# Eleven one-hot tables to ten in a recommendation tower, and layer 3 in three parts

### What does this kernel compute?

```python
e = stack([tbl_i[ids[:, i]] for i in range(26)], axis=1)      # 512 x 26 x 128, float32
combined = concatenate([dense[:, None, :], e], axis=1)        # 27 features of each sample
inter = einsum('bfd,bgd->bfg', combined, combined)
z = concatenate([dense, inter[:, iu, ju], dense], axis=1)     # 351 pairs, upper triangle
h = maximum(z @ W_top1 + b_top1, 0)                           # 607 -> 512
h = maximum(h @ W_top2 + b_top2, 0)                           # 512 -> 256
y = h @ W_top3                                                # 256 -> 1
```

### Which lines change?

`FIRST_TILE` now has ten entries: eight tables for all tiles, one from tile 1 (three tiles) and one from tile 2 (two tiles). The gathers are 18, 17, 16 and 16 a tile, 67 in all. Layer 3 is done in three parts: tiles 0 and 1 ahead of gram 3 into a free part of another bank, tile 2 between gram 3 and the pairs of tile 3, tile 3 at the end. The load of the first tile's ids is issued by ScalarE's queue instead of SyncE's.

```diff
-FIRST_TILE = [0] * 8 + [2] * 3
+FIRST_TILE = [0] * 8 + [1, 2]
...
+EARLY = 2
...
@@ PE_ORDER
-    ("hot", 9, 0), ("rows", 1, 4), ("hot", 9, 1),
-
-    ("gram", 1, 0), ("hot", 9, 2), ("gram", 1, 1), ("rows", 2, 0), ("gram", 1, 2), ("pairs", 0, 0), ("hot", 10, 0),
-    ("gram", 1, 3), ("layer1_open", 0, 0), ("layer1", 0, 0), ("layer1", 0, 1), ("rows", 2, 1), ("pairs", 1, 0), ("hot", 10, 1),
-    ("hot", 10, 2), ("layer2", 0, 0), ("layer2", 0, 1), ("rows", 2, 2), ("rows", 2, 3), ("layer1_open", 1, 0),
-    ("layer1", 1, 0),
+    ("rows", 1, 4), ("hot", 9, 0),
+
+    ("gram", 1, 0), ("hot", 9, 1), ("gram", 1, 1), ("rows", 2, 0), ("gram", 1, 2), ("pairs", 0, 0), ("hot", 9, 2),
+    ("gram", 1, 3), ("layer1_open", 0, 0), ("layer1", 0, 0), ("layer1", 0, 1), ("rows", 2, 1), ("pairs", 1, 0),
+    ("layer2", 0, 0), ("layer2", 0, 1), ("rows", 2, 2), ("rows", 2, 3), ("layer1_open", 1, 0), ("layer1", 1, 0),
...
     ("layer1", 2, 0), ("layer1", 2, 1), ("rows", 3, 3), ("layer1_dense", 3, 0), ("layer1_dense", 3, 1),
+    ("layer3_early", 0, 0),
 
     ("gram", 3, 0), ("gram", 3, 1), ("layer2", 2, 0), ("gram", 3, 2), ("gram", 3, 3), ("layer2", 2, 1),
-    ("layer1_dense", 3, 2), ("pairs", 3, 0), ("layer1_dense", 3, 3), ("pairs", 3, 1), ("layer1_pairs", 3, 0),
-    ("layer1_pairs", 3, 1), ("layer1_pairs", 3, 2), ("layer3_early", 0, 0), ("layer2", 3, 0), ("layer3", 3, 0),
+    ("layer1_dense", 3, 2), ("layer3", 2, 0), ("pairs", 3, 0), ("layer1_dense", 3, 3), ("pairs", 3, 1),
+    ("layer1_pairs", 3, 0), ("layer1_pairs", 3, 1), ("layer1_pairs", 3, 2), ("layer2", 3, 0), ("layer3", 3, 0),
...
@@ DVE_ORDER (its entries for table 10 go, as ScalarE's do)
-    ("square", 3, 0), ("square", 3, 1), ("layer1", 3, 0), ("layer3_early", 0, 0), ("layer2", 3, 1), ("layer3", 3, 0),
+    ("layer3_early", 0, 0), ("square", 3, 0), ("square", 3, 1), ("layer3", 2, 0), ("layer1", 3, 0), ("layer2", 3, 1),
+    ("layer3", 3, 0),
...
         def y_ps(t):
 
-            if t == LAST:
-                return gram_ps[0:1, 0:P]
-            return gram_ps[FEATURE_PAD * t:FEATURE_PAD * t + 1, GRAM_COLS // 2:GRAM_COLS // 2 + P]
+            if t < EARLY:
+                return act_ps[FEATURE_PAD * t:FEATURE_PAD * t + 1, (C1 // 2 + 1) * P:(C1 // 2 + 2) * P]
+            first = GRAM_COLS // 2 * (LAST - t)
+            return gram_ps[0:1, first:first + P]
...
-            sp.dma_start(index[:, 0, :], by_tile_ids[:, 0, :]).then_inc(ids_in[0], 16)
             send_ids(sp, 0)
...
                 elif name == "layer2" and t < LAST:
+                    if t == 2 and q == 0:
+
+                        pe.wait_ge(y_copied, EARLY)
...
                 elif name == "layer3_early":
 
-                    pe.wait_ge(square_turned, TILES)
-                    for early in range(LAST):
-                        for m in range(C2):
+                    pe.wait_ge(relu1_by_act, C1 // 2 * (EARLY + 1))
+                    for m in range(C2):
+                        for early in range(EARLY):
                             wait_relu2(early, m)
                     for m in range(C2):
-                        for early in range(LAST):
+                        for early in range(EARLY):
                             last = pe.matmul(y_ps(early), w3_sb[:, m:m + 1], hidden2[:, early, m, :],
                                              start=(m == 0), stop=(m == C2 - 1))
                     last.then_inc(layer3_ready, 1)
                 elif name == "layer3":
+
+                    pe.wait_ge(square_turned, TILES)
...
         @block.scalar
         def _(act):
+            act.dma_start(index[:, 0, :], by_tile_ids[:, 0, :]).then_inc(ids_in[0], 16)
...
                 elif name == "layer3_early":
                     dve.wait_ge(layer3_ready, 1)
-                    for early in range(LAST):
+                    for early in range(EARLY):
                         dve.tensor_copy(y_row(early), y_ps(early)).then_inc(y_copied, 1)
                 elif name == "layer3":
-                    dve.wait_ge(layer3_ready, 2)
+                    dve.wait_ge(layer3_ready, t - EARLY + 2)
```

More of the change, by code:

```diff
@@ L128 @@
     ("hot", 5, 0), ("rows", 1, 0), ("onehots", 7, 0), ("hot", 6, 0), ("rows", 1, 1), ("onehots", 8, 0),
-    ("hot", 7, 0), ("rows", 1, 2), ("onehots", 9, 0), ("rows", 1, 3), ("hot", 8, 0), ("onehots", 10, 0),
-    ("rows", 1, 4), ("hot", 9, 0), ("rows", 2, 0), ("pairs", 0, 0), ("layer1", 0, 0),
-    ("rows", 2, 1), ("pairs", 1, 0), ("hot", 10, 0), ("layer2", 0, 0), ("rows", 2, 2),
+    ("hot", 7, 0), ("rows", 1, 2), ("onehots", 9, 0), ("rows", 1, 3), ("hot", 8, 0), ("rows", 1, 4),
+    ("rows", 2, 0), ("pairs", 0, 0), ("hot", 9, 0), ("layer1", 0, 0), ("rows", 2, 1), ("pairs", 1, 0),
[1 row of a table added]
     ("rows", 2, 3), ("layer1", 1, 0), ("layer2", 1, 0), ("rows", 3, 0), ("layer2", 1, 1), ("rows", 3, 1),
@@ L140 @@
     ("onehots", 6, 0), ("split", 6, 0), ("onehots", 7, 0), ("split", 7, 0), ("w1_sum", 0, 0), ("onehots", 8, 0),
-    ("split", 8, 0), ("onehots", 9, 0), ("split", 9, 0), ("onehots", 10, 0), ("square", 0, 0), ("split", 10, 0),
+    ("split", 8, 0), ("onehots", 9, 0), ("split", 9, 0), ("square", 0, 0),
     ("square", 1, 0), ("layer1", 0, 0), ("layer2", 0, 1), ("layer1", 1, 0), ("square", 2, 0), ("layer1", 2, 0),
-    ("square", 3, 0), ("square", 3, 1), ("layer1", 3, 0), ("layer3_early", 0, 0), ("layer2", 3, 1), ("layer3", 3, 0),
+    ("layer3_early", 0, 0), ("square", 3, 0), ("square", 3, 1), ("layer3", 2, 0), ("layer1", 3, 0), ("layer2", 3, 1),
+    ("layer3", 3, 0),
 ]
@@ L196, in build_tower @@
         w3_sb = sbuf("w3_sb", [P, C2])
-        y_sb = sbuf("y_sb", [P, 2 * P])
+        y_sb = sbuf("y_sb", [P, 3 * P])
         hot_ps = [psum(f"hot_ps{i}") for i in range(2)]
@@ L316, in y_ps @@
         def y_ps(t):
-            if t == LAST:
-                return gram_ps[0:1, 0:P]
-            return gram_ps[FEATURE_PAD * t:FEATURE_PAD * t + 1, GRAM_COLS // 2:GRAM_COLS // 2 + P]
+            if t < EARLY:
+                return act_ps[FEATURE_PAD * t:FEATURE_PAD * t + 1, (C1 // 2 + 1) * P:(C1 // 2 + 2) * P]
+            first = GRAM_COLS // 2 * (LAST - t)
+            return gram_ps[0:1, first:first + P]
         def y_row(t):
-            at = 0 if t == LAST else FEATURE_PAD * t
-            return y_sb[at:at + 1, P * (t == LAST):P * (t == LAST) + P]
+            at = FEATURE_PAD * t if t < EARLY else 0
+            return y_sb[at:at + 1, P * max(0, t - EARLY + 1):P * max(1, t - EARLY + 2)]
         def wait_features(engine, t):
@@ L335, in send_ids @@
             sp.dma_start(ids_row[:, a:b, :].rearrange("p k b -> p (k b)"), own).then_inc(ids_row_in[g], 16)
+        by_tile_ids = ids.rearrange("(t p) f -> p t f", p=P)
         def table_source(k):
@@ L341, in _ @@
         def _(sp):
-            by_tile_ids = ids.rearrange("(t p) f -> p t f", p=P)
             def send_table(k):
                 sp.dma_start(raw_of(k), table_source(k)).then_inc(table_in[k], 16)
-            sp.dma_start(index[:, 0, :], by_tile_ids[:, 0, :]).then_inc(ids_in[0], 16)
             send_ids(sp, 0)
```

### Where does the old version spend its time?

One profiled execution on the slowest core, in us unless ns is written; L12 is line 12 of the kernel. 1 busy time (PEld: TensorE's weight loads), 2 busy tenths in 40 slices (PEclk: granted clock), 3 DMA queues, 4 the chain that ended last, 5 costly groups with the idle time before them and its releaser, 6 DMA issues.

```text
span 107.5 us, 3624 instructions
## 1 busy us (share of the span) xinstructions
PE 99.5 (93%) x1582; PEld 70.9 (66%) x1586; DVE 57.6 (54%) x120; ACT 55.5 (52%) x93; POOL 67.3 (63%) x75
## 2 busy tenths in 40 slices
PE   6699999999999999999989989999999889858992
PEld 6444454545455454547768768999998779747980
DVE  0699999997959397939245902421020601006052
ACT  5574989595957987756657131234502542112210
POOL 3777787887777777878777777777777771000000
DMA  1998868669899255553622222221122221000000
GB/s 37 295 343 341 224 267 251 242 202 337 237 359 279 82 113 189 110 183 49 242 56 55 55 49 55 73 55 49 49 55 55 58 69 26 6 0 6 0 1 0
DMA packets 6867, 13.85 MB, mean 129 GB/s; under 512 B 2369, under 2 KB 3141, under 8 KB 6852
## 3 DMA queue, kind: packets, MB, share of 16 engines
q1 hardware_dynamic: 4740, 9.30, 25.9%
q0 software_dynamic: 2112, 4.33, 15.5%
HBM read 13.62 MB, written 0.00 MB: 127 GB/s over the span
## 4 chain that ended last, share of the span: by engine, by line
POOL 57%; issue 20%; PE 14%; DMA 4%; DVE 2%; POOLq 1%; ACT 0%
POOL rows L399 57%; PE gram_ps L478 3%; DMA rows<-table,index 2%; PE dve_ps L425 2%; PE act_ps L425 2%; PE feat_ps L531 2%; DMA index<-ids 2%; PE hot_ps L425 1%; POOLq L161 1%; PE feat_ps L466 1%; DVE square L658 1%; PE act_ps L524 1%; PE feat_ps L487 1%; PE gram_ps L549 1%; PE gram_ps L543 1%
## 5 line engine op out<-in xcount | busy, mean ns | idle before, releaser
L399 POOL DMA_INDIRECT rows<-table,index x66 | 66.4, 1006 | 20.9 <-issue 19.8
L628 DVE TENSOR_SCALAR onehot<-ids_row,row_of 128x512 bf16<-128x512 int16 (+1 forms) x67 | 19.0, 354 | 11.6 <-PE hot_ps L457 9.0
L577 ACT ACTIVATE feat<-hot_ps 128x512 f32<-128x512 f32 (+1 forms) x11 | 11.6, 1055 | 14.0 <-PE hot_ps L457 14.0
L457 PE MATMUL hot_ps<-onehot,table_hot 128*128 128x512 bf16 (+1 forms) x86 | 18.0, 349 | 0.9 <-DVE onehot L628 0.8
L457 PE MATMUL hot_ps<-onehot,table_rest 128*128 128x512 bf16 (+1 forms) x87 | 18.2, 350 | 0.1
L457 PE MATMUL hot_ps<-onehot,table_low 128*128 128x512 bf16 (+1 forms) x87 | 18.2, 350 | 0.1
L478 PE MATMUL gram_ps<-feat 128*32 128x27 f32 x1024 | 13.6, 195 | 2.7 <-issue 2.6
L586 ACT ACTIVATE feat<-feat_ps 128x512 f32<-128x512 f32 (+2 forms) x18 | 11.9, 665 | 8.2 <-PE feat_ps L466 8.1
L478 PEld LDWEIGHTS gram_ps<-feat 128*32 128x32 f32 x1024 | 11.4, 109 | 5.9 <-issue 4.9
L567 ACT ACTIVATE distance<-ids_row,minus_row 128x512 f32<-128x512 int16 (+1 forms) x21 | 13.7, 652 | 2.6 <-DMA ids_row<-ids_hot 2.3
L457 PEld LDWEIGHTS hot_ps<-onehot,table_low 128*128 128x128 bf16 x88 | 8.4, 98 | 7.8
(11 more groups left out here) (53 smaller groups left out, 72.8 us busy)
## 6 DMA issues: line engine op xcount, KB each, us to landing
table_hot<-table_padded SPq DMA_DIRECT2D x10, 512.0 KB, 3.9
rows<-table,index POOLq DMA_INDIRECT x66, 3.1
w_pairs<-w_top_by_pair SPq DMA_DIRECT2D x1, 702.0 KB
table_hot<-table_padded SPq DMA_DIRECT2D x2, 256.0 KB, 3.2
ids_row<-ids_hot SPq DMA_DIRECT2D x1, 512.0 KB, 4.9
w_dense<-w_top_by_pair SPq DMA_DIRECT2D x1, 512.0 KB
w_sb<-w_top SPq DMA_DIRECT2D x1, 512.0 KB
ids_row<-ids_hot SPq DMA_DIRECT2D x1, 384.0 KB, 5.2
```

Of the source, the lines that this page charges most:

```text
L399: pool.indirect_dma_start(out=rows[:, row_slot[t] + gathers[t].index(i), :], out_offset=None, in_=tables[i], in_offset=bass.IndirectOffset ...
L457: last = pe.matmul(bank, words[:, D * c:D * (c + 1)], onehot_of(k, c), start=(limb == 0 and c == 0), stop=(limb == LIMBS - 1 and c == SMAL ...
L577: act.activation(feature_slot(1 + len(gathered) + late_first().index(k), FIRST_TILE[k]), by_tile(hot_bank(k)), ACT.Copy).then_inc(hot_copi ...
L628: dve.tensor_scalar(onehot_of(k, c), ids_of(k), row_of[:, c:c + 1], None, ALU.is_equal)\
```

### How fast was the old version?

| | us |
|---|---|
| median of 3 runs | 110.96 (110.35 to 111.3) |
| profiled execution, its own time | 109.32 |
| its span in the trace | 107.5 |
| TensorE busy | 99.5 (93%) |
| GpSimd busy | 67.3 (63%) |
| VectorE busy | 57.6 (54%) |
| ScalarE busy | 55.5 (52%) |
| chain that ended last: GpSimd / issue / TensorE / DMA | 57% / 20% / 14% / 4% |

### Did it help?

Slower: a run takes 3.7% more time than it did.

The changed kernel takes 114.72 us (median of 6 runs, 113.35 to 116.27) against 110.05 us for the kernel before (6 runs, 109.48 to 111.3); the ratio is 1.0367, 95% interval 1.0268 to 1.0466.

What follows compares the result with a forecast made beforehand. The prediction took GpSimd's gathers, one after another, to bound the kernel. Its terms, +1.1 +0.23 +0.05 -0.5 -0.3, summed to +0.6 us, for an expected 111.5 us, between 110.4 and 112.4.

Steps and rivals of the forecast that it cites:

- From there the transposes, ScalarE's copy, the gram products and the layers follow in series to the end: Behind the last gather's landing near 90.6 us: these steps run one after another, so a later landing delays the end.
- One more gather, +1.25 us less 0.15 of slack, +1.1: In GpSimd's chain: 67 gathers for 66, the added one ahead of the end, +1.25 us less about 0.15 slack.
- Fewer splits and less traffic would shorten the gathers, -0.3: Gathers average 0.06 us over 0.94; fewer splits and 512 KB less traffic perhaps take 0.3 us of that excess.
- The ids load on ScalarE's queue at zero: At the front: issuing the index load on another queue was held to cost or gain nothing.
- A fourth row in the last unit, +0.23: Behind the last gathers: one more transpose, about 0.11 us, and a ScalarE copy about 0.12 us longer.
- layer 3 products ahead of gram 3, +0.05: Four of six layer 3 products go into the 0.35 us gap ahead of gram 3, overfilling it by perhaps 0.05.
- Layer 3 out of the stretch behind layer 1 of tile 3, -0.5: At the tail: layer 3 of tiles 0 to 2 leaves this stretch, whose 12 records hold TensorE up to 0.61 us: -0.5.
- Products taken from TensorE buy nothing where the gathers decide: In the tables' products: 640 columns for 768 free TensorE some 1.3 us, with no gain where gathers decide.
- The rival of the prediction: TensorE paces the run; 1.3 us of products and 0.5 at the tail count: about 109.7 us; faster by over 1%: 0.10.

Runs made afterwards that it cites:

- c_ids_sp: The changed kernel with the first ids load issued by SyncE again, TensorE's program the same: 114.19 us, ratio 1.0365 to the kernel before.
- f_tables_nopad: The kernel before with the tables' change alone, layer 3 and ids load as before, no idle waits: 114.09 us, ratio 1.0304 to the kernel before.
- e_pad14: The changed kernel with 14 notes of idle waits (15 instructions) added to TensorE's program: 115.78 us, ratio 1.0307 to the kernel before.

### Why was the prediction wrong?

The main cause of the measured 3.7% is where TensorE's instructions stand. Its breaks stand whole multiples of 256 instructions apart (961 to 3265), and its program came in 12 packets of 16 KB, which are taken for blocks of 256. The change takes a table's products out, so that the wait for the last gathers stands 49 instructions earlier, in front of a block's edge instead of behind it. No packet started then between 84.41 us and 95.68, 0.86 us into the gram products of tile 3, where the kernel before had one at 88.22, 3.9 us ahead of them. TensorE stands still for 2.46 us where it stood for 1.24, and runs at half clock behind it (granted clock 0.65 between 98 and 102 us, against 1.0). Those gram products with the layer 2 work in them took 7.65 us in place of 5.05. With 30 idle instructions added and nothing else, the changed kernel took 111.8 us, 1.6% over the kernel before, and that stretch 4.74 us; with the tables changed alone it was 111.55 us (1.6% over) while idle instructions held the place, and 114.09 us (3.0% over) without them. How exactly a wait delays the fetch is inferred from seven kernels' packet times, not tested by itself.

In the profiled executions, which are 5.24 us apart, the other large part is the 2.44 us up to the last transposes: one more gather (1.25), a first gather 0.3 us later, and gathers that took 1.1 us longer in all, less 0.2 that TensorE had been behind.

Point by point, against the forecast of 111.5 us (110.4 to 112.4):

- "From there the transposes, ScalarE's copy, the gram products and the layers follow in series to the end" is the step that failed. It let the stretch behind the last gathers keep its length but for the pieces that were named. The gram products in it grew by 2.60 us. The stall of 1.24 us was in the trace before, with no engine or DMA to blame, and no term asked what set its length.
- One more gather, +1.25 us less 0.15 of slack, +1.1: borne out. With the tables changed alone the last gather started 1.37 us later and the last transposes 1.64 us later.
- Fewer splits and less traffic would shorten the gathers, -0.3: wrong. They spent 4.4 us over 0.94 each before (66.4 us for 66) and 5.4 us in the changed kernel (68.4 us for 67); the five other kernels with 67 gathers spent 4.2 to 5.5 us. Nothing shows a gain.
- The ids load on ScalarE's queue at zero: nearly. The first gather started at 3.1 to 3.5 us in the three kernels with it and at 2.7 to 2.9 us in the others, 0.3 us or somewhat more on the gathers' chain; with the load alone put back on SyncE the kernel took 114.19 us, within the spread of the changed one's runs.
- A fourth row in the last unit, +0.23, and layer 3 products ahead of gram 3, +0.05: 0.03 where TensorE was not waiting for the gathers (1.35 us against 1.32 from the last transposes to the gram products), 0.29 against the 0.28 forecast in the changed kernel, where it was and the early layer 3 products stood there too.
- Layer 3 out of the stretch behind layer 1 of tile 3, -0.5: mis-sized. The 0.54 us did go, but tile 2's product was put right behind its own layer 2, waits for ScalarE's relu there (0.61 us for 4 records), and holds up the pairs' transposes, which start at 104.4 us though VectorE's copy was done at 103.9. From the end of gram 3 to the last copy of y 0.09 us were left of the gain.
- Products taken from TensorE buy nothing where the gathers decide: right. More than that, TensorE then idled 2.6 us for the gathers at 87 us with the tables changed alone, and the layer 1 products behind it ran at half clock until 91 us (granted clock 0.50 from 87.7 us).
- The rival of the prediction, TensorE pacing the run and the time falling to 109.7 us, did not come.

The forecast of +0.6 us was made from a base of 110.96 us, the median of three runs; six runs put the base at 110.05. Even with the place of the instructions held the sum was short: 1.6% or 1.7 us, of which the gathers made 1.4, because the 0.5 for layer 3 and the 0.3 for shorter gathers did not come. The rest, 2.1% more, is the block's edge.

### What carries over to other kernels?

In gram 3 TensorE consumed instructions faster than they came in (10 ns for a weight load and its product, 256 instructions in 1.28 us, against 2.3 to 2.7 us from a packet's start to work going on), and a change ahead of it that removed 48 idle instructions moved the time from 1.6 to 3.0% over the kernel before. In a kernel with such a stretch, look in it for idle time put down to "issue", count instructions to it, and see what wait stands just in front of a block's edge. Before judging a change of schedule, time it with idle instructions that hold the hot stretch in its place; and if an edge falls badly, a few idle waits in a stage with slow products are a cheap repair (30 took the changed kernel from 114.72 to 111.8 us).

### What did the runs show of the hardware?

- The queue taken for TensorE's program had packets of 16 KB, 12 in the runs of 3,176 to 3,224 records, 13 in the one of 3,444. From the start of a packet in gram 3 to work going on were 2.3 to 2.7 us, of which the packet itself was 0.9 to 1.4.
- Where the wait for the last gathers stood behind the edge at 2497 (2510 to 2529), a packet started at 88.2 to 89.5 us, during layer 1; where it stood in front (2480 to 2495), none started until 0.7 to 1.2 us into the gram products. That a packet is asked for as the stream passes the edge in front of it is the author's inference from these times; no run tests it by itself. In the four kernels of the second kind TensorE's wait for ScalarE's copy, ahead of gram 3, ended at 94.58 us (after), 94.56 (c_ids_sp), 93.37 (f_tables_nopad) and 95.39 (e_pad14), and the packet started 1.10, 0.97, 1.12 and 1.39 us later; what sets that time is not shown.
- After the long breaks of 2.4 us in gram 3 the granted clock fell to half (0.5 in the traces) for 3.4 us, starting 0.2 to 0.8 us after work had gone on, in three of the four profiles, and for 6.8 us, starting 1.2 us after, in the fourth; after the breaks of 0.9 to 1.2 us it did not. In four kernels, beside idle times of 1.6 to 2.7 us that ended at 86.8 to 88.3 us, the same clock began at 86.6 to 87.9 us and held in layer 1 of tile 2 (3.4 us, 6.8 in e_pad14). Eight records of layer 2 took 1.51 to 2.00 us behind the breaks of those three in place of 1.09.
- Semaphore waits that are satisfied took TensorE's queue 51 ns each and cost nothing visible in a stage whose products followed each other every 0.22 us (records of 379 ns, eight in 1.89 us): with 48 such instructions gram 3 started at 93.76 us, without at 93.54, and among the 221 of the longest program the products of five tables took 28.7 us, as without.
